# The down product's 64-row tile with weights stationary, in a mixture-of-experts kernel

**Profiler page.** One profiled execution on the slowest core, in us unless ns is written; L12 is line 12 of the kernel. 1 busy time (PEld: TensorE's weight loads), 2 busy tenths in 40 slices (PEclk: granted clock), 3 DMA queues, 4 the chain that ended last, 5 costly groups with the idle time before them and its releaser, 6 DMA issues. The chain is left out here.

```text
span 1126.4 us, 20478 instructions
## 1 busy us (share of the span) xinstructions
PE 1021.1 (91%) x7376; PEld 632.1 (56%) x7377; DVE 690.8 (61%) x1265; ACT 540.7 (48%) x882; POOL 192.4 (17%) x209
## 2 busy tenths in 40 slices
PE   6877599799999999999999999999998996984896
PEld 4434444466666556566557765765774445872453
DVE  5277855455666555476455665565565786668774
ACT  3623544245654545465454664555565422224764
POOL 0030075102011101012102111201211760002000
PEclk9998599999999999999999999999999998996998
DMA  8600166344665445456445665554657640000001
GB/s 295 231 1 37 58 147 149 108 150 166 203 231 195 164 138 194 157 197 209 145 162 196 209 233 172 196 198 149 211 206 256 195 142 1 1 0 0 1 19 56
DMA packets 118593, 162.73 MB, mean 144 GB/s; under 512 B 9697, under 2 KB 87537, under 8 KB 118562
## 3 DMA queue, kind: packets, MB, share of 16 engines
q1 hardware_dynamic: 104530, 130.30, 35.1%
q0 software_dynamic: 11328, 30.15, 8.2%
q10 hardware_dynamic: 2704, 1.87, 0.5%
HBM read 147.51 MB, written 14.78 MB: 144 GB/s over the span
## 5 line engine op out<-in xcount | busy, mean ns | idle before, releaser
L922 DVE SCALAR_TENSOR_TENSOR w_lo<-raw,w_hi 128x1024 f16<-128x1024 f32 x144 | 171.6, 1222 | 40.2 <-ACT w_hi L853 40.2
L1021 PE MATMUL gate_ps<-x_hi,w_hi 128*128 128x256 f16 (+2 forms) x576 | 171.6, 298 | 12.5 <-DVE hid L927 5.0
L1022 PE MATMUL gate_ps<-x_lo,w_hi 128*128 128x256 f16 (+2 forms) x576 | 171.3, 297 | 0.0
L1023 PE MATMUL gate_ps<-x_hi,w_lo 128*128 128x256 f16 (+2 forms) x576 | 171.2, 297 | 0.0
L1022 PE MATMUL up_ps<-x_lo,w_hi 128*128 128x256 f16 (+2 forms) x576 | 170.6, 296 | 0.0
L1021 PE MATMUL up_ps<-x_hi,w_hi 128*128 128x256 f16 (+2 forms) x576 | 170.6, 296 | 0.0
L1023 PE MATMUL up_ps<-x_hi,w_lo 128*128 128x256 f16 (+2 forms) x576 | 170.6, 296 | 0.0
L853 ACT ACTIVATE w_hi<-raw 128x1024 f16<-128x1024 f32 x144 | 146.0, 1050 | 5.5 <-SPq L764 5.5
L1021 PE MATMUL y_ps<-w_hi,h_hi 128*128 128x512 f16 (+1 forms) x384 | 148.4, 387 | 0.0
L1023 PE MATMUL y_ps<-w_hi,h_lo 128*128 128x512 f16 (+1 forms) x384 | 146.3, 381 | 0.0
L1022 PE MATMUL y_ps<-w_lo,h_hi 128*128 128x512 f16 (+1 forms) x384 | 146.3, 381 | 0.0
(11 more groups left out here) (233 smaller groups left out, 1476.6 us busy)
## 6 DMA issues: line engine op xcount, KB each, us to landing
raw<-in_gate_up SPq DMA_DIRECT2D x96, 512.0 KB, 4.2
raw_last<-in_gate_up SPq DMA_DIRECT2D x32, 512.0 KB, 3.9
raw<-in_down SPq DMA_DIRECT2D x32, 512.0 KB, 4.6
raw_last<-in_down SPq DMA_DIRECT2D x32, 512.0 KB, 3.9
weights<-in_f SPq DMA_DIRECT2D x3, 2816.0 KB, 16.5
slot_y<-y_sb POOLq DMA_DIRECT2D x16, 512.0 KB, 4.1
raw<-in_sgate SPq DMA_DIRECT2D x6, 512.0 KB, 6.4
raw<-in_sup SPq DMA_DIRECT2D x6, 512.0 KB, 8.3
```

Of the source, the lines that this page charges most:

```text
L922: V.scalar_tensor_tensor(w_lo[:, j % RING, c], raw[j % RING][:, c], W_SCALE, w_hi[:, j % RING, c], ALU.mult, ALU.subtract).then_inc(split_ ...
L1021: T.matmul(out, hi_a, hi_b, start=first, stop=False)
L1022: T.matmul(out, hi_a, lo_b, start=False, stop=False)
L1023: return T.matmul(out, lo_a, hi_b, start=False, stop=last)
```

**Old kernel.**

- time, median of 3 runs: 1130.51 us (1128.3 to 1133.18)
- profiled execution, its own time: 1128.04 us
- its span: 1126.4 us
- TensorE matmuls busy: 1021.1 us, 91% of the span
- TensorE weight loads busy: 632.1 us, 56%
- VectorE / ScalarE / GpSimd busy: 690.8 / 540.7 / 192.4 us
- mean granted TensorE clock: 0.961
- bytes moved by DMA: 162.73 MB, mean 144 GB/s
- TensorE's waits from 260 to 880 us: 5.0 us for VectorE's hid, 2.9 us for rows by DMA, 1.6 us for VectorE's x_lo

**Computes.**

```python
gu = jnp.einsum('th,ehi->eti', x, gate_up_proj)      # h = 512, i = 2 * 1024
gate, up = jnp.split(gu, 2, axis=-1)
h = jax.nn.silu(gate) * up
expert_out = jnp.einsum('eti,eih->eth', h, down_proj)  # i = 1024, h = 512
routed = jnp.einsum('te,eth->th', aff, expert_out)
sh = jax.nn.silu(x @ shared_gate_w) * (x @ shared_up_w)
shared = sh @ shared_down_w
```

**Patch.** For wide units the third tile of the down product is computed transposed. Its weights are stationary, 128x128 at a time, and 64 hidden rows move; four such blocks of 64 columns lie side by side in bank y_ps2. ScalarE scales and copies them to SBUF as third, and four transposes bring them to bank y_ps3 as 64 rows of 512. In the first half the new matmuls follow the two full tiles of each piece; in the second half all of them come ahead of the full tiles. In narrow units TensorE only raises the semaphore, and ScalarE makes the same copy of whatever is in the bank. ScalarE's new copy stands ahead of the split of the next unit's first two weight pieces.

```diff
+THIRD = CAP - 2 * P
...
+        third = sb("third", [P, KC, THIRD])
...
+        third_ps = y_ps[2][:, 0:KC * THIRD].rearrange("p (k n) -> p k n", k=KC)
...
                 act.wait_ge(y_summed, u + 2)
                 act.wait_ge(y_free, u + 1)
-                for j, w in enumerate(ROUTED):
-                    ins = S.mul(y_sb[0:w, j, :], y_ps[j][0:w, :], 1.0 / W_SCALE)
-                ins.then_inc(y_taken, 1)
+                for j in range(2):
+                    S.mul(y_sb[:, j, :], y_ps[j][:, :], 1.0 / W_SCALE)
+                S.copy(y_sb[0:THIRD, 2, :], y_ps[3][0:THIRD, :]).then_inc(y_taken, 1)
+
+            def take_third(u):
+
+                act.wait_ge(third_summed, u + 1)
+                S.mul(third[:, :, :], third_ps, 1.0 / W_SCALE).then_inc(third_ready, 1)
...
                 unit(u + 1, CAP)
                 turn(u + 2, CAP)
+                take_third(u)
                 for j, part in FIRST_HALVES:
                     hi(u + 2, j, part)
                 take(u)
...
-            def three(out, hi_a, lo_a, hi_b, lo_b, first, last):
-                T.matmul(out, hi_a, hi_b, start=first, stop=False)
-                T.matmul(out, hi_a, lo_b, start=False, stop=False)
-                return T.matmul(out, lo_a, hi_b, start=False, stop=last)
+            def three(out, hi_a, lo_a, hi_b, lo_b, first, last, **flags):
+                T.matmul(out, hi_a, hi_b, start=first, stop=False, **flags)
+                T.matmul(out, hi_a, lo_b, start=False, stop=False, **flags)
+                return T.matmul(out, lo_a, hi_b, start=False, stop=last, **flags)
+
+            def add_third(m, hi_w, lo_w):
+
+                c = slice(2 * P, CAP)
+                for o in range(KC):
+                    oc = slice(o * P, (o + 1) * P)
+                    mm = three(third_ps[:, o, :], hi_w[:, m % DOWN_K, oc], lo_w[:, m % DOWN_K, oc], h_hi[:, m, c], h_lo[:, m, c],
+                               m == 0 and o == 0, m == FH - 1, skip_group_check=True)
+                return mm
...
                 n = sum(tiles)
+                wide = tiles[-1] < P
...
-                    steps = [(k, i) for k in range(DOWN_K) for i in range(len(tiles))]
+                    steps = [(k, i) for k in range(DOWN_K) for i in range(len(tiles)) if tiles[i] == P]
+                    if d == 1 and next_rows and not (isinstance(U, int) and U == 0):
+                        if wide:
+                            for m in range(DOWN_K, FH):
+                                mm = add_third(m, hi_w, lo_w)
+                            mm.then_inc(third_summed, 1)
+                        else:
+                            pe.sem_inc(third_summed, 1)
...
                         mm = three(y_ps[i][0:w, :], h_hi[:, m, c], h_lo[:, m, c], hi_w[:, k, :], lo_w[:, k, :],
                                    m == 0, m == FH - 1)
+                        if wide and d == 0 and i == 1:
+                            mm = add_third(m, hi_w, lo_w)
...
                     elif next_rows:
+                        if wide:
+                            pe.wait_ge(third_ready, U)
+                            pe.nop(nofuse=True)
+                            for o in range(KC):
+                                mm = T.transpose(y_ps[3][0:THIRD, o * P:(o + 1) * P], third[:, o, :], ident[:, :])
                         mm.then_inc(y_summed, 1)
```

More of the change, by code:

```diff
@@ L724, in experts @@
         y_summed = sem("y_summed")
+        third_summed = sem("third_summed")
+        third_ready = sem("third_ready")
         y_taken = sem("y_taken")
```

**After the run.** Faster: a run takes 2.4% less time than it did.

The changed kernel took 1105.22 us (median of 8 runs, 1100.97 to 1107.77) against 1131.57 us for the kernel before (8 runs, 1128.3 to 1134.05). The ratio is 0.9763, with a 95% interval of 0.9743 to 0.9784. It is 26.4 us faster, where about 10 us were forecast.

What follows compares the result with a forecast made beforehand. TensorE was taken to bound the expert loop. A wide unit wins 5.1 - 2.8 - 0.9 - 0.1 = 1.3 us and eight win about 10 us, giving 1120.5 us, between 1115 and 1128 us.

Steps and rivals of the forecast that it cites:

- the price of what was removed: Wide unit's down product: removing 24 third-tile matmuls of 512 columns, at 0.213 us each by streamed columns, saves 5.1 us.
- The price of the transposes: End of a wide unit: four added FP32 transposes of 128 columns, scaled from 0.57 us for 320 columns, cost about 0.9 us.
- the wait: TensorE's extra wait in a wide unit, put at 0.1 us.
- The thin matmuls: Wide unit's down product: 96 added matmuls of 64 columns under 128x128 weights cost 29 ns apiece, 2.8 us.
- the feared loss: Thin matmuls held by weight loads: at 75 ns apiece 7.2 us, unit loses 3.1 us, kernel 1155 us; slower chance 0.08.
- ScalarE and VectorE had slack: Next unit's weight splits: ScalarE idled 4.45 us, starts 1.5 us later; VectorE's second split ends about two microseconds before needed.

**Why the prediction had the direction right and the size wrong.**

The forecast was 1120.5 us, in a range of 1115 to 1128. The kernel took 1105.22 us.

**The main cause of the 26.4 us is that the third tile's product cost 7.02 us of each of eight wide units and now costs 3.27 us.** With the third tile left out of the kernel before, a wide unit took 38.68 us; the kernel before took 45.70 and the changed one 41.95. TensorE sets the unit's length in all three: in stretches of 44.90, 41.10 and 37.80 us between two result copies of a wide unit (the kernel before, the changed one, the one without the tile) its matmuls were busy all the time. Eight times 3.75 us is 30.0 us; the 3.6 us that are missing from the measured 26.4 were, by the two profiled executions, lost outside these units, and their cause is open.

**The step that failed is the price of what was removed.** The prediction gave the tile's 24 matmuls 0.213 us each, 5.1 us in all, from the columns that they stream. That is what they would cost among their like: in the kernel before with 128 stationary columns for the tile in place of 64, and the same 512 columns moved, a wide unit took 43.86 us and the tile cost 5.18 us (43.86 - 38.68). The other 1.84 us were boundaries. Each of eight pieces went from 128-column to 64-column weights and back, and at each of the two the weight load began with its own matmul and not with the one before. With the four pieces of a half grouped, six of the eight pairs of boundaries fell away and the unit lost 1.34 us, 0.22 us a pair. The changed kernel has 128 stationary columns in the tile's products, so it has none of these pairs there. The Trainium skill, in "TensorEngine Tiling (Array Packing)", section Tiling Modes, says that "Mode switching requires drain": a change of the tiling mode empties the engine first. These traces show a cost of 0.22 us a pair at the change of size in FP16 products, which fits that sentence. They don't show that it is a change of mode: they don't tell which mode an instruction ran in, nor whether the engine had emptied (the late load begins 0.31 us after the start of the matmul before it, whose record lasts 0.38 us, with a modelled end). That the boundary costs is shown; why it does is not.

**The price of the transposes was too high, by the same mistake.** The prediction scaled 0.57 us, the time from one turned group of rows to the next, by the columns, and came to 0.9 us, with 0.1 us more for the wait. With the transposes and their wait taken out, the unit fell by 0.44 us. The 0.57 us were themselves to a large part boundaries, between transposes over 128 and over 64 partitions: with all three over 128 partitions a group took 0.33 us, 0.11 us for each. The transposes of the change are four alike, and their first load goes ahead of the first transpose. The weight loads of the changed kernel at the end of a wide unit show it; the first transpose's own start is 264.01 us.

```profile
263.36 0.10 PEld L1035 LDWEIGHTS y_ps<-w_lo,h_hi 128*128 128x128 f16 x1
263.58 0.10 PEld L1036 LDWEIGHTS y_ps<-w_hi,h_lo 128*128 128x128 f16 x1
263.79 0.55 PEld L1104 LDWEIGHTS y_ps<-ident,third 128*64 128x64 f32 x4
264.34 0.10 PEld L1034 LDWEIGHTS gate_ps<-x_hi,w_hi 128*128 128x128 f16 x1
```

**The thin matmuls were priced right, and the feared loss didn't come.** The prediction took 29 ns apiece from the scan, 2.8 us for 96. Without the transposes, the changed kernel's unit is 2.83 us above that without the third tile (41.51 - 38.68). The strongest way to the other side was that a long run of them would be held by its weight loads, of 98 ns each in the records. In a run of 48 the starts still stand 0.03 us apart, in TensorE's timeline of the changed kernel:

```profile
258.77 0.19 PE L1035 MATMUL y_ps<-h_lo,w_hi 128*128 128x64 f16 x1
258.80 0.19 PE L1036 MATMUL y_ps<-h_hi,w_lo 128*128 128x64 f16 x1
258.83 0.38 PE L1034 MATMUL y_ps<-w_hi,h_hi 128*128 128x512 f16 x1
```

**ScalarE and VectorE had slack, as forecast.** The splits of the next unit's weights began later, and ScalarE still idled 1.45 us before the result came. VectorE's four splits of that unit ran from 413.69 us for 4.63 us, so the second ended at about 416.1 us (an estimate from these figures). TensorE's next gate product began at 417.75 us, right behind the transposes: a margin of some 1.7 us, where about 2 were forecast. Narrow units, where the new copy does nothing of use, kept their 34.7 us.

**The sum, and what it leaves.** Per wide unit: 7.02 us off, 2.83 and 0.44 on, 3.75 us won, against 5.1, 2.8 and 1.0 in the forecast. Over eight units the price of what was removed was 15.4 us too low, and that of the transposes 4.5 us too high. Eight units make 30.0 us, and the medians differ by 26.4. The two profiled executions say where the rest may lie: the changed kernel's reached the first result of the loop 4.7 us later than the sum allows, and took 1.9 us more from its last result to the scan's first transpose and 0.4 us more behind it (30.0 - 4.7 - 1.9 - 0.4 = 23.0, the spans differ by 23.1). In the stretch ahead of the loop's first result TensorE waited 3.7 us for a gather of rows, and 2.6 us before, and its granted clock was lower afterwards. From the view by stretches, the kernel before and then the changed one (us of the stretch; PE, PEld, DVE, ACT and POOL busy; granted clock; DMA share; GB/s):

```profile
200.00:220.00 20.00, 16.55 (x76) 7.85 (x77) 9.07 (x12) 5.49 (x8) 4.64 (x5) 0.91 0.41 140
220.00:240.00 20.00, 20.00 (x149) 14.42 (x148) 12.00 (x17) 11.12 (x18) 0.00 (x0) 1.00 0.30 106
```

```profile
200.00:220.00 20.00, 16.61 (x60) 7.10 (x60) 8.28 (x11) 5.50 (x8) 4.63 (x5) 0.74 0.43 146
220.00:240.00 20.00, 18.87 (x129) 13.19 (x130) 10.11 (x15) 7.95 (x14) 0.00 (x0) 0.91 0.16 55
```

A clock of 0.74 is a mix of 1.2 and 2.4 GHz. The changed kernel without its transposes had 0.91 and 1.00 there, and made up 4.2 us ahead of the loop's first result. But the kernel before with the tile's stationary columns widened to 128, which has nothing of the change, had 0.83 and 0.91 there. Its loop's first result came at 267.01 us, 5.1 us later than the 261.87 us that its shorter unit allows (263.71 - 1.84), and it waited only 2.4 us for the gather. So the loss can come without the change, and without a longer gather. What brings it on, and whether the change makes it more frequent, is open; no run isolated it.

**What to carry to other kernels.**

Price a small matmul by the distance to its neighbours in the timeline, across the boundary, and not by its columns: look where its weight load begins. If FP16 weights of 64 columns alternate with full ones, try first to widen them to full size or to group them; here that alone gave 13.1 us and 9.3 us by the medians. Making the full-size operand stationary and moving the few rows went further: the tile cost 7.02 us of a unit as it was, 5.18 us widened, and 3.27 us turned round, with thin matmuls at 29 ns and 0.44 us for the transposes back. So about half of the 3.75 us came from the boundaries, and the rest from the cheaper shape.

**What was not expected of the hardware.**

- A change of the stationary size in FP16 products from 128x128 to 128x64 and back cost 0.22 us a pair. Each side had 0.41 to 0.42 us without a weight load, and matmul starts 0.31 us apart where 0.22 is the rule.
- The change from FP16 weights of 128x128 to FP32 weights of 128x64, in front of the transposes, showed no such gap: the load began at 263.79 us, 0.22 us ahead of its transpose. So the column count alone doesn't decide.
- An FP32 transpose of a 128x128 block cost 0.11 us among its like. With one of three over 64 partitions, a group took 0.57 us and not 0.33.
- Matmuls with new 128x128 weights each and 64 moving columns kept 29 ns over a run of 48, though each weight load is recorded at 0.10 us.
